# Softmax sums divided out within the transposing product, in a gated cross-attention and mixture-of-experts kernel

**Profiler page.** How to read it: one execution, slowest core, us unless ns; L and a number is a source line. 1 busy time by engine, 2 the same in 40 slices (tenths; PEclk the granted TensorE clock), 3 DMA queues, 4 the chain that set the end, 5 groups by cost and what they waited for, 6 DMA issues and landing times.

```text
span 1111.9 us, 13633 instructions
## 1 busy us (share of the span) xinstructions
PE 1076.5 (97%) x5034; PEld 511.7 (46%) x5034; DVE 646.9 (58%) x1108; ACT 427.7 (38%) x636; POOL 491.6 (44%) x460
## 2 busy tenths in 40 slices
PE   7999997989999999999999999999999999999998
PEld 3556553434444444444444444444444444444443
DVE  3779767777645554556455545564555555554442
ACT  3577864444324432343243423432233323331220
POOL 3269984556316531554145522553166315631110
PEclk9999998999999999999999999999999999999998
DMA  5222100111101110011101110111011101100112
GB/s 175 72 76 76 35 23 1 39 39 38 39 1 39 31 45 1 3 36 42 35 1 38 39 38 1 39 38 38 1 38 38 39 1 38 38 1 1 39 38 76
DMA packets 22065, 39.68 MB, mean 36 GB/s; under 512 B 2672, under 2 KB 3312, under 8 KB 22000
## 3 DMA queue, kind: packets, MB, share of 16 engines
q1 hardware_dynamic: 20864, 38.29, 10.4%
q10 hardware_dynamic: 1136, 0.53, 0.2%
HBM read 34.62 MB, written 4.19 MB: 35 GB/s over the span
## 4 chain that ended last, share of the span: by engine, by line
PE 84%; DVE 8%; issue 3%; POOL 3%; ACT 2%; DMA 1%; SPq 0%; DVEq 0%; POOLq 0%; ACTq 0%
PE bank L1364 16%; PE bank L1367 16%; PE bank L1366 16%; PE bank L1432 10%; PE bank L1433 10%; PE bank L1434 10%; PE bank L1482 1%; PE bank L1446 1%; PE bank L1529 1%; POOL xl L457 1%; PE bank L1442 1%; PE bank L1471 1%; DVE nmax L970 1%; PE bank L1493 1%; DMA out_bc<-in_L_xattn_out_b_dram 1%
## 5 line engine op out<-in xcount | busy, mean ns | idle before, releaser
L1364 PE MATMUL bank<-xh,wset 128*128 128x512 f16 x896 | 339.7, 379 | 5.5 <-DVE tiles L999 2.6
L1367 PE MATMUL bank<-xh,wset 128*128 128x512 f16 x896 | 339.6, 379 | 0.0
L1366 PE MATMUL bank<-xl,wset 128*128 128x512 f16 x896 | 339.6, 379 | 0.0
L509 POOL TENSOR_TENSOR slot_l<-tiles,slot_h 128x512 f16<-128x512 f32 x128 | 148.0, 1157 | 424.0 <-ACT slot_h L680 423.9
L680 ACT CAST slot_h<-tiles 128x512 f16<-128x512 f32 x128 | 79.1, 618 | 396.1 <-PE bank L1434 164.5
L1432 PE MATMUL bank<-wset,slot_h 128*128 128x512 f16 x512 | 195.3, 381 | 3.3 <-POOL slot_l L509 3.3
L1433 PE MATMUL bank<-wset,slot_h 128*128 128x512 f16 x512 | 195.3, 381 | 0.0
L1434 PE MATMUL bank<-wset,slot_l 128*128 128x512 f16 x512 | 195.1, 381 | 0.0
L1297 DVE SCALAR_TENSOR_TENSOR acc<-bank,coef,acc 128x512 f32<-128x512 f32 x128 | 95.6, 750 | 160.7 <-PE bank L1434 159.4
L999 DVE TENSOR_TENSOR tiles<-bank,tiles 128x512 f32<-128x512 f32 x160 | 110.3, 689 | 82.0 <-PE bank L1367 44.6
L1002 DVE SCALAR_TENSOR_TENSOR tiles<-bank,h_scale,tiles 128x512 f32<-128x512 f32 x160 | 119.5, 747 | 57.8 <-PE bank L1367 57.8
(11 more groups left out here) (166 smaller groups left out, 1133.2 us busy)
## 6 DMA issues: line engine op xcount, KB each, us to landing
raw<-in_L_ffn_Wg_dram SPq DMA_DIRECT2D x8, 1024.0 KB, 5.2
raw<-in_L_ffn_Wu_dram SPq DMA_DIRECT2D x8, 1024.0 KB, 5.1
raw<-in_L_ffn_Wd_dram SPq DMA_DIRECT2D x8, 1024.0 KB, 5.1
acc<-in_x_dram SPq DMA_DIRECT2D x8, 512.0 KB, 5.0
out_dram<-acc SPq DMA_DIRECT2D x16, 256.0 KB, 2.0
tiles<-in_ctx_dram SPq DMA_DIRECT2D x7, 512.0 KB, 3.7
tiles<-in_ctx_dram ACTq DMA_DIRECT2D x1, 512.0 KB, 3.9
wset<-in_L_xattn_ln_gamma_dram SPq DMA_DIRECT2D x1, 256.0 KB, 3.9
```

The costliest lines, as they stand in the source:

```text
L509: nc.gpsimd.tensor_tensor(slot_l[:, o], of, slot_h[:, o], ALU.subtract).then_inc(hl_ready, 1)
L1364: nc.tensor.matmul(ps[:], a, xh[:, form_x, k, tok], start=(fresh and k == 0), stop=False, skip_group_check=True)
L1366: nc.tensor.matmul(ps[:], a, xl[:, form_x, k, tok], start=False, stop=False, skip_group_check=True)
L1367: last = nc.tensor.matmul(ps[:], b, xh[:, form_x, k, tok], start=False, stop=(k == 1), skip_group_check=True)
```

**Old kernel.**

- median of 3 runs: 1110.09 us (1109.16 to 1112.37)
- profiled execution: 1113.88 us, span 1111.9 us, mean granted clock 0.992
- TensorE busy (PE): 1076.5 us, 97% of the span
- VectorE, ScalarE, GpSimd busy: 646.9, 427.7, 491.6 us
- chain of work that ended last: PE 84%, DVE 8%, issue 3%, POOL 3%, ACT 2%
- longest wait of TensorE for ScalarE in the first 230 us: 2.7 us, the output projection in the drain for the rectified hidden tile (L727)

**Task.**

```python
def _L0_xattn_ref(input1, input2, ...):          # input1 = layernorm(x), input2 = ctx_2048
    theta_x = jnp.einsum('ld,bdt->btl', theta_w, input2) + theta_b
    phi_x = jnp.einsum('ld,bdt->blt', phi_w, input1) + phi_b[:, None]
    scores = jnp.einsum('btl,bls->bts', theta_x, phi_x)      # 8 x 512 x 512
    p = jax.nn.softmax(scores, axis=-1)
    g_x = jnp.einsum('ld,bdt->btl', g_w, input1) + g_b
    t_x = jnp.einsum('bts,bsl->blt', p, g_x)
    # layernorm of t_x over (l, t), gamma, beta, relu
    return jnp.einsum('ol,blt->bot', out_w, h) + out_b[None, :, None] + input2

x = x + tanh(g_xattn) * _L0_xattn_ref(layernorm(x), ctx_2048, ...)
x = x + tanh(g_ffn) * _L0_ffn_ref(layernorm(x), ...)         # eight experts, mixed by a router
```

**Change tried.** ScalarE no longer multiplies `prob` by the inverted row sums. It multiplies the 128 x 128 identity by them, one diagonal matrix for each of the four blocks, in a tile that is free in the attention. TensorE then makes `prob` block times diagonal, by a product in place of the transpose, which gives the block transposed with its rows scaled.

```diff
@@ build
         phi = tiles[:, 5]
+        diag = tiles[:, 6].rearrange("p (j n) -> p j n", n=P)
@@ scalar, turn
                     for j in range(TT):
-                        nc.scalar.activation(prob[:, j], prob[:, j], ACT.Copy, scale=rinv[:, j:j + 1]) \
+                        nc.scalar.activation(diag[:, j], ident[:], ACT.Copy, scale=rinv[:, j:j + 1]) \
                             .then_inc(prob_ready, 1)
@@ tensor, transpose_prob
                 for t in range(TT):
-                    last = nc.tensor.transpose(ps_tr[j % 2][:, t * P:(t + 1) * P], prob[:, t, j * P:(j + 1) * P], ident[:])
+                    last = nc.tensor.matmul(ps_tr[j % 2][:, t * P:(t + 1) * P], prob[:, t, j * P:(j + 1) * P], diag[:, t],
+                                            start=True, stop=True)
                 last.then_inc(probT_mm, 1)
```

**After the run.** Slower: a run takes 0.74% more time than it did.

The changed kernel takes 1118.09 us, median of 5 runs (1116.79 to 1120.01), against 1110.09 us for the kernel before, run in turn with it (1108.92 to 1112.48). The ratio is 1.0074, with a 95% interval of 1.0056 to 1.0092: 6.2 to 10.2 us slower, 8.2 us in the middle. The forecast was slower, by 13.4 us, and its range began at 1118.5 us.

What follows compares the result with a forecast made beforehand. TensorE was taken to set the pace in the attention turns, with the other engines waiting for it. The sum was 1110.1 + 15.6 - 2 = 1123.7 us; the prediction was 1123.5 us, range 1118.5 to 1127 us.

Steps and rivals of the forecast that it cites:

- Two passes for a product, one for a transpose: Attention turns on TensorE: 128 transposes (14.4 us) become 256 passes of f32 product (30.0 us), 15.6 us more.
- Some 2 us come back: TensorE's transposes: longer first ones outlast the wait for VectorE's odd-bank eviction, up to 1.6 us, plus a little at the drain.
- ScalarE's relief lies off the path: Rescaling shrinks from 512 columns to 128: ScalarE gains perhaps 0.3 us a block, some 10 us, nearly all off the path.

Runs made afterwards that it cites:

- ScalarE's part alone: Against the kernel before, ScalarE builds the small diagonals but TensorE transposes the unscaled exponentials, leaving out the division by the sums: 1108.48 us, ratio 0.9999.

**Why the direction and the mechanism were right, and the return was too small.**

**The main cause of the measured outcome.** The f32 product with the diagonal runs in two passes (instructions of TensorE in the trace) where the transpose ran in one, on the engine that sets the end. In the timelines the sixteen series of transposes, less the waits inside them, hold TensorE for 14.9 us, and the sixteen series of products for 29.4 us: 14.4 us more. About half of it reached the path, 7.15 us in the traces and 8.2 us in the times, because TensorE had waits in the attention turns that the longer products fill, and a slow stretch of the clock behind one of them that went with it. With every product issued twice the kernel took 1143.85 us, 26 us more than the changed kernel (27.85 us in the traces) for 256 more passes of 0.112 us (28.7 us), so a pass costs nearly its full length once those waits are filled.

**Two passes for a product, one for a transpose: right.** The forecast read this from the counts of another f32 product in the trace before (128 instructions for 64 calls). The trace after has 256 instructions for the 128 calls. It put 0.117 us on each, from that other product; measured over the series it is 29.4 / 256 = 0.115 us. The added work is 14.4 us where 15.6 us were forecast, 1.2 us too much: the products were put 0.6 us too high (30.0 us), the transposes 0.5 us too low (14.4 us, from one series; the sixteen take 14.9 us).

The Trainium skill, in the section TensorE Precision Notes of FP8 and Floating Point Precision, says that true FP32 takes four passes through the array. Those are not the trace's instructions, of which there are two, but the traces agree in length: an f16 product of 512 columns starts every 0.216 us, so 128 columns are an estimated 0.054 us, and the two instructions of a product of 128 columns, 2 x 0.112 us, are about four times that; a transpose is two times that.

**Some 2 us come back: the step that failed.** The forecast counted one wait of the transposes for VectorE's eviction, 1.6 us, and "a little" of ScalarE's relief. The drain is the stretch where the eighth sequence's transposes stand between the first products of the experts. Between the start of the second sequence's turn and the router's first product behind the drain, TensorE took 162.11 us before and 169.26 us after, so 14.4 - 7.15, or 7.3 us, came back:

| term | us |
|---|---|
| passes added | +14.4 |
| waits inside the series of transposes (eviction 0.41 and 1.23, issue 0.40) | -2.04 |
| steps that waited at the mean for statistics and logits from VectorE | -2.1 |
| TensorE at its lower clock level behind one of those waits | -1.7 |
| steps that waited for ScalarE ahead of the drain (0.44 and 0.72) | -1.2 |
| small steps, the rest | -0.25 |
| sum on the path | +7.1 |

The clock's term is eight passes of 512 columns right behind a wait for the statistics: 2.65 and 2.57 us for four each before, behind 1.83 us of waiting, and 1.80 and 1.72 us after, behind 0.95 us. The granted clock was 0.50 in the middle of that slow stretch, the lower of TensorE's two levels (1.2 GHz), and 1.00 there after the change. The waits for statistics, 3.0 us before and 1.7 us after, were in the list of waits before and were left out of the sum. They shrink because VectorE's queue doesn't move as far as TensorE does. At the longest of them, the product that TensorE runs ahead of it begins 2.27 us later than before (53.92 against 51.65 us), the statistics only 1.39 us later (56.58 against 55.19 us), and the wait is shorter by the difference, 0.88 us. The wait for the evicted bank goes in the same way. In the turn at 120 us it looks like this before (timeline of GpSimd, VectorE and TensorE):

```profile
116.96 1.07 PE L1471 MATMUL bank<-ident,slot_h 128*128 128x128 f32 x8
...
118.77 0.70 POOL L529 TENSOR_TENSOR rstd<-ve,neg_half 128x2 f32<-128x2 f32 x1
...
119.51 0.68 DVE L1076 SCALAR_TENSOR_TENSOR nmr<-mv,rstd 128x2 f32<-128x2 f32 x1 [2.21 <-POOL rstd L529]
...
121.33 0.68 DVE L966 COPY slot_l<-bank 128x512 f32<-128x512 f32 x1
...
122.06 0.66 PE L1471 MATMUL bank<-ident,slot_h 128*128 128x128 f32 x4 [1.23 <-DVE slot_l L966]
```

and after:

```profile
120.88 2.03 PE L1472 MATMUL bank<-tiles,slot_h 128*128 128x128 f32 x16
...
122.21 0.70 POOL L530 TENSOR_TENSOR rstd<-ve,neg_half 128x2 f32<-128x2 f32 x1
...
122.94 0.67 DVE L1077 SCALAR_TENSOR_TENSOR nmr<-mv,rstd 128x2 f32<-128x2 f32 x1 [1.73 <-POOL rstd L530]
...
124.46 2.19 PE L1472 MATMUL bank<-tiles,slot_h 128*128 128x128 f32 x16
...
124.76 0.68 DVE L967 COPY slot_l<-bank 128x512 f32<-128x512 f32 x1
```

The transposes begin 3.92 us later, GpSimd's inverse root (`rstd`), for which the VectorE instructions ahead of the eviction wait, only 3.44 us. When VectorE starts the eviction at 124.76 us, TensorE is still at the first eight passes of its second sixteen, which don't need that bank. Of the wait of 1.23 us some 0.2 us is left: that series takes 2.02 us where the others like it take 1.79 us.

**ScalarE's relief lies off the path: right.** Smaller rescaling alone, with the transposes as they were, took 1108.48 us against 1108.76 us for the kernel before, ratio 0.9999 (0.9986 to 1.0012). The product alone, with ScalarE's full rescaling kept, took 1118.72 us, ratio 1.0082, the same as the whole change within the interval. The 1.2 us that the relief gives ahead of the drain stay only where TensorE is also slower behind it; with the transposes kept, 1.1 us of lead at the drain's first transposes is 0.07 us when the last are done, lost to waits for GpSimd and for VectorE's eviction.

**The range.** 14.4 - 2 = 12.4 us would have been forecast with the measured lengths of the series. Against the 8.2 us of the times (6.2 to 10.2) the rest of the miss, some 4 us, is waiting and clock that were not counted.

**What to carry to other kernels.**

Before an f32 transpose is turned into a product that also scales, count its instructions: here a true f32 product cost twice the transpose's passes, and taking work from an engine that TensorE seldom waited for didn't pay for them. When work is added to the engine that sets the pace, sum every short wait of that engine in the stretch, not only those at the changed line, and take from the price those whose releaser doesn't move with it; that allowance is paid once. A wait can also be worth more than its length where a slow stretch of the clock follows it.

**What the runs showed of the hardware.**

TensorE fell to its lower level behind a wait of 1.83 us, in the kernel before and in the one with ScalarE's part alone, and the next eight passes of 512 columns took about 1.7 us longer, at a granted clock down to 0.50. In the changed kernel, where that wait was 0.95 us, with the product alone and with every product twice, it didn't, nor did it behind a wait of 1.23 us in the kernel before. So more work on TensorE won this time back, which the forecast had not counted. Each kernel's stretch is read from one profiled execution, and that the length of the wait is what brings the clock down was not tried by itself.
